# TensorE transposes for the activations of an attention and feed-forward layer, with later weight requests

### Which function is being tuned?

```python
def ref(x, Wq, Wk, Wv, Wo, W, A1, A2, bias):     # x: 16 sequences x 2048 rows x 1024, f32
    q, k, v = (einsum('bhsd,hde->bhse', heads(layernorm(x)), w) for w in (Wq, Wk, Wv))  # 16 heads of 64
    qf, kf = elu(q) + 1, elu(k) + 1
    kv = einsum('bhsd,bhse->bhde', kf, v);  z = sum(kf, axis=2)
    ctx = einsum('bhsd,bhde->bhse', qf, kv) / (einsum('bhsd,bhd->bhs', qf, z) + 1e-6)
    x = x + layernorm(merge(ctx) @ Wo)
    return x + layernorm(tanh(layernorm(x) @ W @ A1 @ A2 + bias))
```

### What does the change do?

All 48 DMA transposes go. Rows of the second 16 tiles are turned by TensorE in `t1` and copied by ACT in `cache`, as the first 16 were. The second normalisation's rows are turned by a new `t2` on TensorE, in the slot after their normalisation, into a PSUM buffer that attention or the feed-forward product also uses, and copied out by a new `xn2t` on DVE; attention of a later tile waits for that copy. The loads of `wq`, `a2` and `wv` are requested in slot 6 and not at the start. The row means of W's 8 pieces come from `bn_stats` on DVE and no longer from an ACT pass (Wo's still do). The last tile is finished and stored in two halves, and the last two tiles are split between steps of a slot. `T` is the slot, `s` is `T - 24`.

```diff
...
+    def ps_turn2(g):
+
+        if g < NT:
+            return ps_th[1]
+        return ps_tg if ps_att(g) is PS_G else ps_t[0]
...
-            def turn_a(g):
-                t = g % NT
-                e.wait_ge(g_xn, g + 1)
-                e.wait_ge(p_q, t // 4 * 4 + 4)
-                e.wait_ge(p_k, t + 1 if t < 2 else g - 1)
-                e.dma_start_transpose(out=xnt3[:, :, t * 128:(t + 1) * 128], in_=xn_b[g % 3]
-                                      ).then_inc(s_ta[g % 2], 16)
-
-            def turn2(g):
-                j = g % 2
-                e.wait_ge(g_xn2, g + 1)
-                if g >= 2:
-                    e.wait_ge(p_h, g - 1)
-                e.dma_start_transpose(out=xn2t_b[j].rearrange("p (c n) -> p c n", c=NCH),
-                                      in_=xn2_b[j]).then_inc(s_t2[j], 16)
...
+            def store_last():
+                g = NG - 1
+                e.wait_ge(v_yh, 1)
+                e.dma_start(out=y_d[rows(g), 0:512], in_=x1_b[g % 5][:, 0:512]).then_inc(s_last, 16)
+                e.wait_ge(v_y, g + 1)
+                e.dma_start(out=y_d[rows(g), 512:1024], in_=x1_b[g % 5][:, 512:1024]
+                            ).then_inc(s_out[g % 5], 16)
+
...
                 j = n % 2
-                e.wait_ge(a_sw, n + 1)
-                small(e.tensor_scalar(nw_s[j][:], sw_s[j][:], -1.0 / D, 0.0, ALU.mult, ALU.add))
+                if n < NCH:
+                    e.wait_ge(v_aw, n + 1)
+                    small(e.tensor_scalar(nw_s[j][:], agw_s[j][:, 0:1], -1.0, 0.0, ALU.mult, ALU.add))
+                else:
+                    e.wait_ge(a_sw, n - NCH + 1)
+                    small(e.tensor_scalar(nw_s[j][:], sw_s[j][:], -1.0 / D, 0.0, ALU.mult, ALU.add))
...
                     centre(T)
+                if T == LOAD_LATE:
+                    load("wq", wq_b[:], wq_d)
+                    big("a2", a2_b, a2_d)
+                    load("wv", wv_b[:], wv_d)
...
-                for g in b_tiles(T):
+                for g in b_tiles(T)[:1]:
                     rstd2(g)
-                if b_tile(T - 3) is not None:
+                if b_tile(T - 3) is not None and s - 3 < NG - 1:
...
             def t1(g):
+                s = g - B0 if g < B0 + 4 else g + 2 - B0
                 e.wait_ge(g_xn, g + 1)
-                if g >= 2:
+                if g >= NT:
+                    e.wait_ge(a_xt, g)
+                elif g >= 2:
                     e.wait_ge(a_xt, g - 1)
+                if g == 18:
+                    e.wait_ge(a_gt, 1)
+                elif g == 19:
+                    e.wait_ge(a_kvt, 1)
+                elif 19 < g < B0:
+                    e.wait_ge(a_kv, 2 * (g - 19))
+                elif g >= B0:
+                    if s < 3:
+                        e.wait_ge(v_p, 2 * NCH)
+                    else:
+                        e.wait_ge(a_t, s - 2)
+                    if s == 1:
+                        e.wait_ge(a_den, 2)
+                    elif g == B0 + 6:
+                        e.wait_ge(v_t2, s - 1)
                 for c in range(NCH):
-                    i = e.transpose(chunk(ps_t[g % 2], c), chunk(xn_b[g % 3], c), eye_b[:])
+                    i = e.transpose(chunk(ps_turn(g), c), chunk(xn_b[g % 3], c), eye_b[:])
                 i.then_inc(p_t1, 1)
+
+            def t2(g):
+                e.wait_ge(g_xn2, g + 1)
+                if g in (0, 7):
+                    e.wait_ge(a_xt, B0 + g if g else B0 + 1)
+                if g < 2:
+                    e.wait_ge(v_p, 2 * NCH)
+                elif g < NT:
+                    e.wait_ge(a_t, g - 1)
+                for c in range(NCH):
+                    i = e.transpose(chunk(ps_turn2(g), c), chunk(xn2_b[g % 2], c), eye_b[:])
+                i.then_inc(p_t2, 1)
...
-                if g < NT:
-                    e.wait_ge(a_xt, g + 1)
-                else:
-                    e.wait_ge(s_ta[g % 2], 16 * (t // 2 + 1))
+                e.wait_ge(a_xt, g + 1)
...
+                    e.wait_ge(v_t2, g - 1)
                 for h in range(2):
                     for c in range(NCH):
                         lo = c * 512 + t % 4 * 128
...
                 if h == 0:
-                    e.wait_ge(s_t2[g % 2], 16 * (g // 2 + 1))
+                    e.wait_ge(v_t2, g + 1)
+                    if u is not None and u != B0 + 6:
+                        e.wait_ge(a_xt, u + 1)
+                    if b is not None:
+                        e.wait_ge(a_den, b + 1)
...
                 if b_tile(T - 2) is not None:
-                    ffn_half(s - 2, 0, b)
+                    ffn_half(s - 2, 0, b, k_tile(T))
                 if kvs[1] is not None:
                     kv_piece(seq, kvs[1])
+                if b_tile(T - 1) is not None and s - 1 >= NT:
+                    t2(s - 1)
                 if b_tile(T - 2) is not None:
-                    ffn_half(s - 2, 1, b)
+                    ffn_half(s - 2, 1, b, k_tile(T))
+                for g in b_tiles(T)[1:]:
+                    attend(g)
                 if kvs[2] is not None:
                     kv_piece(seq, kvs[2])
...
+            def weight_means(n):
+
+                j = n % 2
+                wait_xb(e, n + 1)
+                if n:
+                    e.wait_ge(v_aw, n)
+                e.bn_stats(bnw_s[:, 0:6], xb_b[(n + 1) % 3][:, 0:512])
+                e.bn_stats(bnw_s[:, 6:12], xb_b[(n + 1) % 3][:, 512:1024]).then_inc(v_bw, 1)
+                e.wait_ge(v_bw, n + 1)
+                if n >= 2:
+                    e.wait_ge(g_w, n - 1)
+                e.bn_aggr(agw_s[j][:], bnw_s[:]).then_inc(v_aw, 1)
...
+            def xn2t(g):
+
+                e.wait_ge(p_t2, g + 1)
+                if g >= 2:
+                    e.wait_ge(p_h, g - 1)
+                e.tensor_copy(xn2t_b[g % 2][:], ps_turn2(g)).then_inc(v_t2, 1)
...
+            def finish_last():
+
+                g = NG - 1
+                spare = (g + 1) % 5
+                e.wait_ge(g_m4, 1)
+                e.wait_ge(s_out[spare], 16 * ((g - 4) // 5 + 1))
+                e.tensor_scalar(x1_b[spare], t_b[g % 2], mb4_s[g % 2][:], 1.0, ALU.add, ALU.mult
+                                ).then_inc(v_c4, 1)
+                e.wait_ge(v_c4, 1)
+                e.wait_ge(g_r4, g + 1)
+                e.wait_ge(g_xn2, g + 1)
+                for h in range(2):
+                    hs = slice(h * 512, (h + 1) * 512)
+                    i = e.scalar_tensor_tensor(x1_b[g % 5][:, hs], x1_b[spare][:, hs], r4_s[g % 2][:],
+                                               x1_b[g % 5][:, hs], ALU.mult, ALU.add)
+                    i.then_inc((v_yh, v_y)[h], 1)
 
...
                     kf(k_tile(T - 1))
+                if T < NCH:
+                    weight_means(T)
...
                 if scale_at(T) is not None and scale_at(T)[1]:
                     scale_q(*scale_at(T))
-                for g in b_tiles(T):
+                if b_tile(T - 1) is not None and s - 1 < NT:
+                    xn2t(s - 1)
...
                     qf(q_at(T)[0])
+                if b_tile(T - 1) is not None and s - 1 >= NT:
+                    xn2t(s - 1)
...
             def cache(g):
                 t = g % NT
                 e.wait_ge(p_t1, g + 1)
+                if g >= NT:
+                    e.wait_ge(p_q, t // 4 * 4 + 4)
+                    e.wait_ge(p_k, t + 1)
                 e.activation(xnt3[:, :, t * 128:(t + 1) * 128],
-                             ps_t[g % 2].rearrange("p (c n) -> p c n", c=NCH),
+                             ps_turn(g).rearrange("p (c n) -> p c n", c=NCH),
...
                 if k_tile(T - 1) is not None:
                     phi_k(k_tile(T - 1))
-                if T < NT:
-                    cache(T)
+                if k_tile(T) is not None:
...
                     phi_q(q_at(T)[0])
-                if T < NSTAGE:
+                if NCH <= T < NSTAGE:
                     weight_sums(T)
...
```

More of the change, by code:

```diff
@@ L27 @@
 NSTAGE = 2 * NCH
+LOAD_LATE = 6
 def k_tile(T):
@@ L146, in build_nc @@
     ag_s = [A(f"ag_s{i}", [128, 2], F32) for i in range(2)]
+    bnw_s = A("bnw_s", [128, 12], F32)
+    agw_s = [A(f"agw_s{i}", [128, 2], F32) for i in range(2)]
     sw_s = [A(f"sw_s{i}", [128, 1], F32) for i in range(2)]
@@ L163, in build_nc @@
     ps_t = [PS_A[:, i * 512:(i + 1) * 512].bitcast(BF16) for i in range(2)]
-    ps_gt = [ps_t[0], PS_G[:, 0:512].bitcast(BF16)]
+    ps_th = [PS_H[:, i * 512:(i + 1) * 512].bitcast(BF16) for i in range(2)]
+    ps_tg = PS_G[:, 0:512].bitcast(BF16)
+    ps_gt = [ps_t[0], ps_tg]
     ps_kv = [PS_A, PS_G]
@@ L175, in ps_den, with ps_turn @@
     def ps_den(b):
-        return (PS_A if b == 0 else PS_H)[0:16, 512:1024]
+        return PS_A[0:16, 512:1024] if b == 0 else PS_H[0:16, 0:512]
+    def ps_turn(g):
+        if g < NT:
+            return ps_t[g % 2]
+        if g < B0:
+            return ps_t[0]
+        return ps_th[1 if g in (B0, B0 + 6) else 0]
+    def ps_turn2(g):
+        if g < NT:
```

(117 more changed lines are left out.)

### Where does the old version spend its time?

How to read it: one execution, slowest core, us unless ns; L and a number is a source line. 1 busy time by engine, 2 the same in 40 slices (tenths; PEclk the granted TensorE clock), 3 DMA queues, 4 the chain that set the end, 5 groups by cost and what they waited for, 6 DMA issues and landing times.

```text
span 498.7 us, 9296 instructions; the slowest of 8 cores (488.3 to 498.7 us)
## 1 busy us (share of the span) xinstructions
PE 393.2 (79%) x2624; PEld 189.0 (38%) x2624; DVE 272.8 (55%) x325; ACT 318.9 (64%) x462; POOL 306.0 (61%) x490
## 2 busy tenths in 40 slices
PE   0444699997788869598679788997989998989961
PEld 0333455544343434243234344442433443434420
DVE  2354478989599753447265464764463645262412
ACT  1476767995666455377557587885787785655742
POOL 4577776883245265438767656575666676667673
PEclk9999999999998999799879899998999999989987
DMA  7999996656594569922875594784495684875243
GB/s 176 268 238 269 246 261 215 178 143 146 165 149 118 118 181 188 237 66 67 222 163 122 157 250 130 165 208 135 119 218 172 167 220 131 200 224 183 71 126 126
DMA packets 80418, 86.52 MB, mean 173 GB/s; under 512 B 55152, under 2 KB 63472, under 8 KB 80368
## 3 DMA queue, kind: packets, MB, share of 16 engines
q1 hardware_dynamic: 73392, 64.44, 51.0%
q10 hardware_dynamic: 4608, 16.78, 10.9%
q0 software_dynamic: 2368, 4.72, 6.5%
HBM read 60.88 MB, written 16.91 MB: 156 GB/s over the span
## 4 chain that ended last, share of the span: by engine, by line
PE 23%; issue 20%; POOL 20%; DMA 15%; DVE 11%; ACT 6%; SPq 2%; POOLq 1%; ACTq 1%; DVEq 0%
PE PS_H L485 11%; POOL r_s L390 7%; POOL ve_s L388 6%; PE PS_A L485 5%; DVE big_aq L774 5%; DMA xn2t_b<-big_aq 5%; DMA first<-x 4%; PE PS_K L485 3%; PE PS_G L485 3%; DMA xb_b<-wk 2%; POOL mb_s L449 2%; POOL first L402 2%; DVE kf_b L713 2%; ACT junk_b L938 1%; DMA xnt<-first 1%
## 5 line engine op out<-in xcount | busy, mean ns | idle before, releaser
L485 PE MATMUL PS_H<-big_wt,xn2t_b 128*128 128x512 bf16 x432 | 104.9, 398 | 17.3 <-DMA xn2t_b<-big_aq 15.8
L390 POOL TENSOR_TENSOR r_s<-ve_s,pw_s 128x1 f32<-128x1 f32 x128 | 84.4, 660 | 19.6 <-POOL ve_s L388 0.9
L938 ACT ACTIVATE junk_b<-big_aq,nm_s 128x1024 bf16<-128x1024 f32 x32 | 36.8, 1148 | 69.5 <-DVE big_aq L774 69.4
L388 POOL TENSOR_SCALAR ve_s<-ss_s 128x1 f32<-128x1 f32 x96 | 30.2, 314 | 73.2 <-ACT junk_b L938 35.0
L485 PEld LDWEIGHTS PS_H<-big_wt,xn2t_b 128*128 128x128 bf16 x432 | 43.5, 102 | 75.0 <-issue 30.1
L774 DVE SCALAR_TENSOR_TENSOR big_aq<-PS_A,r_s,xb_b 128x1024 f32<-128x1024 f32 x24 | 30.6, 1275 | 74.5 <-POOL r_s L390 74.5
L485 PE MATMUL PS_A<-big_a,qf_b 128*128 128x512 bf16 x256 | 62.9, 403 | 7.9 <-DVE big_aq L774 7.8
L713 DVE SCALAR_TENSOR_TENSOR kf_b<-ex_b,kf_b 128x1024 bf16<-128x1024 bf16 x32 | 43.8, 1369 | 24.2 <-ACT ex_b L870 24.1
L781 DVE SCALAR_TENSOR_TENSOR big_aq<-big_aq,r_s 128x1024 f32<-128x1024 f32 x32 | 40.9, 1278 | 20.8 <-POOL big_aq L432 20.8
L721 DVE SCALAR_TENSOR_TENSOR qf_b<-exq_b,qf_b 128x1024 bf16<-128x1024 bf16 x32 | 46.6, 1458 | 3.4 <-ACT exq_b L880 3.4
L869 ACT ACTIVATE kf_b<-PS_K 128x1024 bf16<-128x1024 f32 x32 | 32.6, 1018 | 20.7 <-PE PS_K L485 16.6
(11 more groups left out here) (95 smaller groups left out, 687.1 us busy)
## 6 DMA issues: line engine op xcount, KB each, us to landing
first<-x ACTq DMA_DIRECT2D x32, 512.0 KB, 6.2
xb_b<-x SPq DMA_DIRECT2D x32, 512.0 KB, 5.0
y<-big_aq SPq DMA_DIRECT2D x32, 512.0 KB, 3.2
rdbc_b<-rden_scratch SPq DMA_DIRECT2D x16, 512.0 KB, 7.5
xb_b<-wt SPq DMA_DIRECT2D x8, 512.0 KB, 13.2
xb_b<-wo SPq DMA_DIRECT2D x8, 512.0 KB, 9.0
big_a<-a POOLq DMA_DIRECT2D x1, 2048.0 KB, 45.1
big_aq<-a POOLq DMA_DIRECT2D x1, 2048.0 KB, 78.2
```

The lines of the kernel that those rows point to most:

```text
L388: small(e.tensor_scalar(ve, var, scale, float(EPS_LN), ALU.mult, ALU.add))
L390: return e.tensor_tensor(dst, ve, pw_s[:], ALU.pow)
L485: return e.matmul(out, lhsT, rhs, start=start, stop=stop, skip_group_check=True)
L938: e.activation(junk(), x1_b[g % 5], AF.Square, bias=nm1_s[:, g:g + 1], accum_out=ss_s[j][:, 1:2]).then_inc(a_s3, 1)
```

### How fast was the old version?

| | before |
|---|---|
| device time, median of 3 runs | 498.6 us (497.27 to 503.2) |
| time of the profiled execution | 500.39 us |
| its span, slowest core (core 1) | 498.7 us |
| spans of the other cores | 488.3 to 492.0 us |
| busy: PE / DVE / ACT / POOL | 393.2 / 272.8 / 318.9 / 306.0 us |
| mean granted TensorE clock, core 1 | 0.957 |
| DMA packets, of those under 512 B | 80418, 55152 |
| load of `a1` (2048 KB), request to landing | 45.1 us |
| load of `a2` (2048 KB) | 78.2 us |
| loads of `wq` and `wv` (256 KB each) | 48.3, 50.0 us |
| DMA transposes: of `xn2` x32, of `xn` x11 and x5, median to landing | 3.4, 4.8, 6.1 us |

### What happened to the run time?

The edit cost 5.2% of the run time.

The changed kernel takes 526.0 us (median of 4 runs) against 498.1 us of the kernel before beside it: the ratio is 1.0515, with a 95% interval of 1.0405 to 1.0624. It is 5% slower, where I forecast 3% faster. One of the four executions of the changed kernel, 546.7 us, was in a slower state with a lower granted clock on one die; it is left out of the ratio. The profiled execution took 524.36 us, with a span of 522.5 us on core 0; the other cores had 517.2 to 521.5 us and granted clocks of 0.967 to 0.974, so the clock (0.957 on the slowest core before) does not explain it.

A forecast was written before the change was run, and what follows sets the result against it. Bounds: loading in the first 60 us, a ring of waits in the first half of later slots, TensorE in the second. Terms -9 - 4 - 10 + 10 - 2 = -15 us gave 483 us, range 467 to 499.

The forecast's parts named there:

- Loading bounds the first 60 us, so 2.6 MB less saves 9 us: First 60 us: DMA engines full at 258 GB/s; moving a2, wq and wv later saves about 10 us, 9 counted.
- Slots 16 to 23 save 4 us: Slots 16 to 23: TensorE transposes and a copy in place of DMA transposes save 4 us.
- The first half loses two hold-ups of 13.4 and 9.5 us and saves 10 us net: First half of later slots: two DMA-transpose hold-ups lose about 17 us; after added transposes and copies, 10 us saved.
- TensorE bounds the second half, and 0.5 us a slot in 20 slots add 10 us: Second half: TensorE, 47.44 of 50 us busy, is the bound; transposes add about 0.5 us in 20 slots, 10 us.
- the copy lies behind the other feed-forward half: Second half: the copy back of the turned rows lies behind the other feed-forward half.
- The rival to the other side, 507 us: Late normalised rows stop TensorE at the second transpose: 1.5 us in 20 slots, half early gain, 507 us; slower 0.13.
- The end saves 2 us: End of the kernel: the split store and the lost DMA transpose save 2 us.

### Why was the prediction wrong?

The forecast was 483 us (467 to 499); the kernel takes 526.0 us against 498.1. A slot is the step of the kernel that brings every engine one tile of 128 rows further; turned rows are transposed rows. Two steps of the forecast failed: it put the waits around the new copies at nothing, and it counted 23 us of savings (9 in the first 60 us, 4 and 10 in the slots after) that did not come.

**The main cause is the place of the new copies in two engines' lists, not the work that they and the transposes bring.** With the DVE copy of the turned rows moved ahead of the residual sum in the second 16 tiles the changed kernel took 513.7 us; with the ACT copy moved behind the attention's square sum as well it took 502.5 us. These two moves, with the same transposes, copies and bytes, bring the ratio to the kernel before from 1.0515 to 1.0287 and to 1.0094, so they return about four fifths of the loss. They do not make the kernel faster than before: the rest of the distance to 483 us is mostly savings that were not there. Each copy has a neighbour in its list that another engine is waiting for. In tiles 16 to 30 DVE runs its copy behind the residual sum and the query features; attention of the next tile needs the PSUM buffer that the copy empties, so attention waited for the residual sum of the tile before it, and the two PSUM buffers of attention in this half no longer let one tile run ahead of the other: TensorE idled behind the copy in 12 slots, 17.1 us in all, up to 2.2 us in one. In the first tiles ACT waited up to 4.8 us for transposes with the square sum of the attention result behind it, and the residual sum of tile 0, which needs that square, came 5.8 us after its attention (2.4 with both copies moved); in the first 16 tiles attention has one PSUM buffer, so the next attention waited for that sum, 3.12 us at tile 1. The move on ACT was measured together with the one on DVE, not alone.

The Trainium skill (PSUM — Partial Sum Buffer, section Engine vs sequencer instructions) says that the queues of ScalarE, VectorE and GpSimd are strictly first in, first out. The trace agrees: ACT idled for 4.81 us while the input of the next instruction in its list had been ready for about 2.6 us (from 172.3 to 174.88).

**Step by step.**

- *Loading bounds the first 60 us, so 2.6 MB less saves 9 us.* Wrong. With the loads requested at the start again the changed kernel took 525.6 us, the same, though the DMA engines were then full again between 30 and 60 us (1.04 and not 0.80). The chain of waits of the changed kernel (what ended last, followed back from 80 us) still has loads up to 42.3 us, then 18 us of engines' work, and then a load of rows requested at 60.2 us, right behind the late weights (54.1 to 56.2 us), which takes 13.57 us where 5.8 is the median (start, duration, what):

```profile
2.44 20.41 DMA xb_b<-wt
...
31.22 11.09 DMA first<-x
...
44.03 1.24 DVE kf_b L806
...
60.23 13.57 DMA first<-x
```

  The eighth piece of W is centred at 59.18 us in the changed kernel and at 59.62 us before. Full DMA engines in a window told what was moved, not that less to move would end it sooner. What sets the pace of 5 to 6 us a slot between 42 and 60 us was not isolated.
- *Slots 16 to 23 save 4 us.* The five slots from 133.2 us on take 35.2 us and took 35.8, so hardly anything. Before, TensorE waited 5.6 us for DMA transposes of the first rows between 105 and 176 us; that is gone, but TensorE now makes these transposes and waits 3.5 us for ACT's copies of them.
- *The first half loses two hold-ups of 13.4 and 9.5 us and saves 10 us net.* The hold-ups are gone, but tiles 0 to 9 take 111.2 us, not 104.7 or less. The sum left out ACT's order; with both copies moved they take 101.0 us. Two such hold-ups in one chain were also the case of one core: on each of the other seven cores of the kernel before the chain holds at most one (8.2 to 11.0 us), and the same tiles took 96.7 to 99.4 us, and the median of the eight is 97.2 us before, 110.6 changed and 101.4 with both copies moved. So on a typical core nothing came of the 10 us, and 4 us are lost even in the better order. What sets the pace of these slots then was not isolated.
- *TensorE bounds the second half, and 0.5 us a slot in 20 slots add 10 us.* The transposes do take 0.44 us a slot (from 403.94 to 404.38 us with the copy moved). In tiles 16 to 30 the loss was 14.3 us, and most of it came from the wait and not from that work: with the copy moved the loss is 3.7 us, and with the second rows on DMA again 1.1 us. I wrote that the copy lies behind the other feed-forward half. That is where the transposes stand on TensorE; I did not read DVE's list, where the copy stands behind two longer instructions, of 1.28 and 1.37 us.
- *The rival to the other side, 507 us.* It had TensorE stop because the rows come late to the transposes, with 1.5 us more in 20 slots (its terms give about 508 us if this holds the 0.5 us of the transposes, and 518 if it comes on top). In the changed kernel they hardly did (no such wait between 345 and 480 us); the copy came late to the attention. The side was right, the wait was another. With the copy moved the rival's wait does appear: TensorE then waits 5.4 us in 6 waits for these rows between 345 and 480 us, and with both copies moved 5.8 us.
- *The end saves 2 us.* From tile 30 to the end the changed kernel takes 32.2 us against 29.7. The last two tiles, of which the sums came 1.2 us apart, now come 8.3 us apart. The copy is the smaller part of that: with the copy moved they are 6.8 us apart, and also with the second rows turned by DMA, without any such copy. To the end it is then 29.8 and 30.4 us, no gain.

What stays open: some 4 us that the kernel with both moves is still slower than the one before (1.0094, 1.006 to 1.0128). In the profiled executions the median core differs by 7.2 us (497.0 against 489.8), of which tiles 0 to 9 lose 4.2 and tiles 16 to 30 lose 3.1. The 14 times 0.44 us of transposes there would be 6.2 us, and the waits for rows are 5.8 us, but no run separates the two. The row means on DVE and the split of the last tiles were not measured alone either.

### What carries over to other kernels?

Where work moves from a DMA queue onto an engine with an ordered list, cost the place and not only the duration: for each new instruction ask what it waits for, what stands behind it in that list, and who waits for its buffer. A copy that empties a PSUM buffer belongs where its input is just ready: ahead of what waits longer, as on DVE here, and behind what can run earlier, as on ACT. A full resource in a window is not yet a bound: here 2.5 MB went out of the window in which the DMA engines were full, and it ended no sooner.

### What did the runs show of the hardware?

- DVE copied 1024 bf16 columns out of PSUM in 0.68 us, where I had allowed the 1.29 us of the f32 residual sum. The Trainium skill (VectorE: DVE Perf Modes, section Why PSUM operands drop a tier) says that a PSUM operand leaves a faster mode to 16-bit data and none to f32; the trace agrees: casting 512 f32 columns out of PSUM took DVE 0.68 us too, as long as 1024 bf16 columns.
- Eight 128 x 128 transposes in a row moved TensorE's next product back by 0.44 us at a granted clock of 1.00, 55 ns each; each has a duration of 0.22 us in the profile, where the ends of TensorE's instructions are modelled. The Trainium skill (TensorE: Matmul & The Clock Gate, Part 4: PE-mode transpose) gives about 390 ns for one alone and about 275 ns in a kernel; the spacing measured here, one behind the other, is a fifth of the latter.
- The 48 DMA transposes were some 50,500 of 80,418 packets. Without them the residual rows landed in 3.5 us and not in 5.0, but what that is worth by itself no run shows.
